# Cross attention maxima: two of thirteen key chunks reduced through the scores of their difference

### What is the reference?

```python
def _L0_xattn_ref(x, y, wq, bq, wk, bk, wv, bv, wo, bo):
    ...
    q = x @ wq.T + bq
    k = y @ wk.T + bk
    v = y @ wv.T + bv
    ...
    scale = 1.0 / jnp.sqrt(jnp.asarray(HEAD_DIM, x.dtype))
    score = jnp.einsum('bhqd,bhkd->bhqk', q, k) * scale
    attn = jax.nn.softmax(score, axis=-1)
    out = jnp.einsum('bhqk,bhkd->bhqd', attn, v)
    ...
    return out @ wo.T + bo
```

### What does the change do?

The chunks become 496 keys wide (the last 452), so 13 remain. For units 1 to 15 chunk 0 is replaced by a chunk of 496 keys, each the difference of a key of chunk 0 and the key of chunk 1, which is projected, split and stacked beside the others (GpSimd subtracts the contexts). With a and b the scores of chunks 0 and 1, max(a, b) = b + max(a - b, 0). In the four ticks at 8, 20, 32 and 44 TensorE computes a - b, and ScalarE, not VectorE, takes its positive part into SBUF (two ACTIVATEs of 128x496, between the exponentials). In the four ticks at 14, 26, 38 and 50 TensorE computes b, and VectorE adds the positive part and takes the maximum in one operation for each head (two of 128x496). The copy of the flipped maxima goes from VectorE to ScalarE, and the flip has no slot in the rotation of the two buffers any more.

```diff
@@ -58,6 +58,11 @@
 PROBS = 12
 EXPS = 2 * KT
 FLIP_AT = 2
+TICK = 496
+KW = KP + TICK
+DIFF_AT = (8, 20, 32, 44)
+PAIR_AT = (14, 26, 38, 50)
+FLIP_EXP = 4 * ((TICKS - AHEAD) // 2) + 2
 VSTEPS = -(-KT // 2)
 VCHUNKS = -(-VSTEPS * P // HALF)
 VTICKS = 4 * VCHUNKS
...
@@ -591,9 +597,11 @@
         def sb(name, shape, dt=F32):
             return m.sb("ca_" + name, shape, dt, ctx)
 
-        self.ks = [sb(f"ks{i}", [P, KP], BF16) for i in range(2)]
+        self.ks = [sb(f"ks{i}", [P, KW], BF16) for i in range(2)]
+        self.stage = sb("stage", [P, 2, TICK])
+        self.turned = m.sem("ca_turned")
...
@@ -637,7 +645,7 @@
 
 
 STACK = 16 * 2 * len(STACK_PARTS)
-KEY_CUTS = (0, 4, 8, 11, NC)
+KEY_CUTS = (0, 4, 8, 11, NC, NC + 1)
 CTX_CUTS = (0, 3, 6, 9, NC)
 EARLY_KEYS = 7
 SPLIT2 = HD * STACK_PARTS[0]
...
             pe.wait_ge(x.ctx_in[CTX_CUTS.index(i)], 16)
         before = [j for j in range(i) if self.bank(j) == self.bank(i)]
         if before:
             pe.wait_ge(self.k_top, before[-1] + 1)
         c, n = x.chunks[i]
-        m.nc.tensor.matmul(m.ps[:, self.bank(i), 0:n], x.wk[:], x.ctxT[:, c:c + n], start=True, stop=True).then_inc(self.k_ps, 1)
+        if i == NC:
+            pe.wait_ge(x.turned, 1)
+        keys = x.ctxT[:, c:c + n] if i < NC else x.stage[0:CD + 1, 0, :]
+        m.nc.tensor.matmul(m.ps[:, self.bank(i), 0:n], x.wk[:], keys, start=True, stop=True).then_inc(self.k_ps, 1)
 
     def top(self, act, i):
...
@@ -975,17 +988,33 @@
 
     def slot(u, n):
 
-        return u * TICKS + n + (u - 1 + (n >= FLIP_AT) if u else 0)
+        return u * TICKS + n
 
     def flip_slot(u):
-        return slot(u + 1, FLIP_AT) - 1 if u + 1 < NU else slot(u, TICKS - 1) + 1
+        return slot(u + 1, 0) if u + 1 < NU else slot(u, TICKS - 2)
 
     def score_bank(u, e):
         return LAST[e % 6] if u == NU - 1 else S[e % 3]
 
-    def bank_chunk(n):
-        c = n // 4
-        return c, c * HALF, min(HALF, KV - c * HALF)
+    def by_act(s):
+        return s >= TICKS and s % TICKS in DIFF_AT
+
+    def left_to_act(s):
+        u, n = divmod(s, TICKS)
+        return 0 if u == 0 else len(DIFF_AT) * (u - 1) + sum(i < n for i in DIFF_AT)
+
+    def reduced(s):
+
+        return s + 1 - left_to_act(s + 1)
+
+    def tile_of(u, n):
+
+        if u and n in DIFF_AT:
+            return NC, KP, TICK, DIFF_AT.index(n)
+        if u and n in PAIR_AT:
+            return 1, TICK, TICK, PAIR_AT.index(n)
+        c, qt = divmod(n if u == 0 else 8 + n - sum(i < n for i in DIFF_AT + PAIR_AT), 4)
+        return c, c * TICK, min(TICK, KV - c * TICK), qt
 
     def sync(sp):
...
@@ -1035,8 +1064,12 @@
                     pe.wait_ge((q_split, q_second)[u], (1, STACK)[u])
                 elif u % 2 == 0:
                     pe.wait_ge(q_stacked[g], STACK)
-            if s >= 2:
-                pe.wait_ge(max_done, s - 1)
+            if s >= 2 and by_act(s - 2):
+                pe.wait_ge(positive, 2 * left_to_act(s - 2) + 2)
+            elif s >= 2:
+                pe.wait_ge(max_done, reduced(s - 2))
+            if u and n == FLIP_AT:
+                pe.wait_ge(mt_ready, u)
             for h in range(2):
                 ins = nc.tensor.matmul(A[s % 2][:, h, 0:width],
                                        x.qs[64 * h:64 * h + SPLIT_ROWS, g, hf * HALF + qt * P:hf * HALF + (qt + 1) * P],
@@ -1045,10 +1078,10 @@
 
         def flip(u):
             s = flip_slot(u)
-            pe.wait_ge(max_done, s - 1)
+            pe.wait_ge(max_done, reduced(s))
             pe.wait_ge(hl_ready, u + 1)
             nc.tensor.transpose(A[s % 2][0:16, 0, 0:P // 2].bitcast(BF16), hl[:].rearrange("p a b c -> p (a b c)"),
-                                m.identb[:]).then_inc(max_ps, 1)
+                                m.identb[:]).then_inc(flip_ps, 1)
 
         def fold(u):
...
@@ -1066,8 +1099,8 @@
                 max_tick(u, n)
                 if u and n == FLIP_AT - 1:
                     flip(u - 1)
-                if u == NU - 1 and n == TICKS - 1:
-                    flip(u)
+            elif n == FLIP_AT - 1:
+                flip(u - 1)
             ticks += 1
 
         def score(u, t, h):
@@ -1076,7 +1109,7 @@
             if u == NU - 1 and e >= 6:
                 pe.wait_ge(probs, n - 5)
             elif u == NU - 1 and e >= 3:
-                pe.wait_ge(max_done, flip_slot(u) + 1)
+                pe.wait_ge(max_done, reduced(NU * TICKS - 1))
             elif n >= 3:
                 pe.wait_ge(probs, n - 2)
...
@@ -1144,7 +1177,7 @@
             next_tick()
             if n < KT:
                 value_tile(n)
...
-            if n % 5 == 1 and EARLY_KEYS + n // 5 < NC:
+            if n % 5 == 1 and EARLY_KEYS + n // 5 <= NC:
                 keys.project(pe, EARLY_KEYS + n // 5)
         for n in range(AHEAD):
             next_tick()
...
                                  ACT.Identity, **kw).then_inc(v_sb, 1)
 
         for i in range(n_v):
-            if EARLY_KEYS + i < NC:
+            if EARLY_KEYS + i <= NC:
                 keys.top(act, EARLY_KEYS + i)
                 keys.middle(act, EARLY_KEYS + i)
             value_rows(i)
+        def flip(u):
+            act.wait_ge(flip_ps, u + 1)
+            if u:
+                act.wait_ge(rows_in, 32 * u)
+            nc.scalar.activation(mt[:], A[flip_slot(u) % 2][0:16, 0, 0:P // 2].bitcast(BF16), ACT.Copy).then_inc(mt_ready, 1)
+
+        def positive_part(u, i, h):
+            s = slot(u, DIFF_AT[i])
+            if h == 0:
+                act.wait_ge(max_ps, s + 1)
+                if i:
+                    act.wait_ge(max_done, reduced(slot(u, PAIR_AT[i - 1])))
+                elif u > 1:
+                    act.wait_ge(max_done, reduced(slot(u - 1, PAIR_AT[-1])))
+            nc.scalar.activation(stage[:, h, :], A[s % 2][:, h, 0:TICK], ACT.Relu).then_inc(positive, 1)
+
+        parts = {2 * (n - AHEAD) + 1 + h: (i, h) for i, n in enumerate(DIFF_AT) for h in range(2)}
+        flip(0)
         for u in range(NU):
             for e in range(EXPS):
                 n = u * EXPS + e
@@ -1219,33 +1270,37 @@
                 nc.scalar.activation(x.prob[:, n % PROBS, :], score_bank(u, e), ACT.Exp, scale=scale).then_inc(probs, 1)
                 if u and e == 3:
                     sums(u - 1)
+                if u + 1 < NU and e in parts:
+                    positive_part(u + 1, *parts[e])
+                if u + 1 < NU and e == FLIP_EXP:
+                    flip(u + 1)
         sums(NU - 1)
         act.wait_ge(atr, 2)
         nc.scalar.activation(attT[:, HALF:NT], m.ps[:, 1, :], ACT.Copy).then_inc(acp[1], 1)
 
     def vector(dve):
         def max_tick(u, n):
-            g, hf, (c, lo, width), qt = u // 2, u % 2, bank_chunk(n), n % 4
+            g, hf, (c, lo, width, qt) = u // 2, u % 2, tile_of(u, n)
             s = slot(u, n)
             dve.wait_ge(max_ps, s + 1)
+            if u and n in PAIR_AT:
+                dve.wait_ge(positive, 2 * left_to_act(slot(u, DIFF_AT[qt])) + 2)
+                for h in range(2):
+                    ins = nc.vector.tensor_tensor_reduce(stage[:, h, :], A[s % 2][:, h, 0:width], stage[:, h, :], 1.0, -3.0e38,
+                                                         ALU.add, ALU.max, mx[:, u % 2, 4 * h + qt, c:c + 1])
+                ins.then_inc(max_done, 1)
+                return
             nc.vector.tensor_reduce(mx[:, u % 2].rearrange("p (h t) c -> p h t c", h=2)[:, :, qt, c:c + 1],
                                     A[s % 2][:, :, 0:width], AX.X, ALU.max).then_inc(max_done, 1)
 
         def maxima(u):
-            dve.wait_ge(max_done, slot(u, TICKS - 1) + 1)
-            m.dve(dve, nc.vector.tensor_reduce(top[:], mx[:, u % 2], AX.X, ALU.max))
+            dve.wait_ge(max_done, reduced(slot(u, TICKS - 1)))
+            if u:
+                dve.wait_ge(mt_ready, u)
+            m.dve(dve, nc.vector.tensor_reduce(top[:], mx[:, u % 2, :, min(u, 1):NC], AX.X, ALU.max))
             t2 = top[:].rearrange("p (h q) -> p h q", h=2)
             m.dve(dve, nc.vector.tensor_scalar(hl[:, :, 0, :], t2, -1.0, None, ALU.mult))
             nc.vector.scalar_tensor_tensor(hl[:, :, 1, :], t2, -1.0, hl[:, :, 0, :], ALU.mult, ALU.subtract).then_inc(hl_ready, 1)
-
-        def flip(u):
-            s = flip_slot(u)
-            dve.wait_ge(max_ps, s + 1)
-            if u:
-                dve.wait_ge(rows_in, 32 * u)
-            nc.vector.tensor_copy(mt[:], A[s % 2][0:16, 0, 0:P // 2].bitcast(BF16)).then_inc(mt_ready, 1)
-            dve.wait_ge(mt_ready, u + 1)
-            dve.sem_inc(max_done, 1)
 
         def fold(u):
             g, hf = u // 2, u % 2
@@ -1278,11 +1333,9 @@
             for n in range(TICKS):
                 if u == 0 and n in (6, 10):
                     split_queries((n - 6) // 4)
-                if u and n == FLIP_AT:
-                    flip(u - 1)
-                max_tick(u, n)
+                if not by_act(slot(u, n)):
+                    max_tick(u, n)
```

(37 more changed lines are left out.)

### Where does the old version spend its time?

The page is one execution under the profiler, slowest core; times in us unless marked ns, Lnnn a source line. Parts: engine busy times, 40 slices in busy tenths (PEclk is TensorE's granted clock), DMA queues, the critical chain, the costliest instruction groups (busy, mean ns, idle before and its releaser), DMA issues. The chain is left out here.

```text
span 1898.1 us, 27183 instructions
## 1 busy us (share of the span) xinstructions
PE 1757.6 (93%) x10114; PEld 519.4 (27%) x10114; DVE 1507.2 (79%) x1822; ACT 1174.3 (62%) x2109; POOL 273.4 (14%) x217
## 2 busy tenths in 40 slices
PE   6989999999999999999999997999679999999698
PEld 3332222222222222222222123334332222222333
DVE  6889999999999999999999856594575676763644
ACT  3328888888888888888888795663253323234322
POOL 2300000000000000000000010704233333337000
PEclk9659999999999999999999897999889999999699
DMA  4113020020010200201130002120100000000011
GB/s 100 21 16 46 1 27 2 1 28 1 10 19 1 28 1 1 28 1 12 16 79 1 1 1 79 35 76 1 45 1 1 1 1 1 1 20 1 1 31 31
DMA packets 23692, 36.39 MB, mean 19 GB/s; under 512 B 6508, under 2 KB 18382, under 8 KB 22783
## 3 DMA queue, kind: packets, MB, share of 16 engines
q1 hardware_dynamic: 23560, 34.65, 9.6%
HBM read 22.55 MB, written 0.52 MB: 12 GB/s over the span
## 5 line engine op out<-in xcount | busy, mean ns | idle before, releaser
L1231 DVE TENSOR_REDUCE at_mx_sb<-ps 128x2 f32<-128x1024 f32 (+1 forms) x832 | 945.6, 1181 | 60.5 <-PE ps L1041 50.1
L1219 ACT ACTIVATE ca_prob_sb<-ps 128x512 f32<-128x512 f32 x1632 | 844.3, 605 | 158.1 <-PE ps L1083 157.2
L1083 PE MATMUL ps<-ca_qs_sb,ca_ks_sb 50*128 50x512 bf16 x1632 | 454.8, 387 | 11.4 <-ACT ca_prob_sb L1219 4.0
L1096 PE MATMUL ps<-ca_prob_sb,ca_vs_sb 128*32 128x512 f32 x3264 | 446.5, 609 | 4.4 <-ACT ca_prob_sb L1219 3.4
L1041 PE MATMUL ps<-ca_ks_sb,ca_qs_sb 48*128 48x512 bf16 (+1 forms) x1664 | 328.3, 388 | 9.6 <-DVE at_mx_sb L1231 8.0
L1083 PEld LDWEIGHTS ps<-ca_qs_sb,ca_ks_sb 50*128 50x128 bf16 x1632 | 111.3, 94 | 505.1 <-ACT ca_prob_sb L1219 443.8
L2541 ACT ACTIVATE vl_prob_sb<-ps 128x1024 f32<-128x1024 f32 x104 | 104.8, 1008 | 226.8 <-PE ps L2436 218.6
L2553 DVE TENSOR_REDUCE vl_mx_sb<-ps 128x2 f32<-128x1024 f32 (+1 forms) x112 | 126.0, 1143 | 56.1 <-PE ps L2414 56.1
L2655 POOL TENSOR_TENSOR vl_total_sb<-vl_total_sb,vl_prob_sb 128x512 f32<-128x512 f32 x96 | 139.3, 1451 | 172.3 <-ACT vl_prob_sb L2541 172.3
L422 POOL PARTITION_ALL_REDUCE im_wsc_sb<-is_sums_sb x1 | 0.5, 491 | 978.2 <-DVE is_sums_sb L415 978.2
L1041 PEld LDWEIGHTS ps<-ca_ks_sb,ca_qs_sb 48*128 48x128 bf16 x1664 | 85.5, 94 | 157.3 <-DVE at_mx_sb L1231 138.9
(11 more groups left out here) (490 smaller groups left out, 1370.4 us busy)
## 6 DMA issues: line engine op xcount, KB each, us to landing
ca_ks_sb<-im_work_sb SPq DMA_DIRECT2D x14, 306.0 KB
mi_weights_sb<-m_w SPq DMA_DIRECT2D x16, 256.0 KB, 3.0
ca_ks_sb<-im_work_sb SPq DMA_DIRECT2D x14, 204.0 KB
im_work_sb<-ctx_T SPq DMA_DIRECT2D x1, 2401.5 KB, 13.1
mi_even_sb<-c_even SPq DMA_DIRECT2D x1, 2048.0 KB, 10.0
mi_anchors_sb<-c_odd SPq DMA_DIRECT2D x1, 2048.0 KB, 9.1
mi_anchors_sb<-c_odd_back SPq DMA_DIRECT2D x1, 2048.0 KB, 7.6
ca_ao_sb<-ctx_rows SPq DMA_DIRECT2D x3, 576.0 KB, 11.3
```

The lines of the kernel that those rows point to most:

```text
L1083: nc.tensor.matmul(score_bank(u, e), x.ks[g % 2][rows, t * P:(t + 1) * P], x.qs[rows, g, hf * HALF:(hf + 1) * HALF], start=True, stop=True ...
L1096: ins = nc.tensor.matmul(PV[32 * k:32 * k + 32, :], vs[:, v:v + 32], x.prob[:, (n0 + 2 * (t % 2) + h) % PROBS, :], start=t < 2, stop=t >= ...
L1219: nc.scalar.activation(x.prob[:, n % PROBS, :], score_bank(u, e), ACT.Exp, scale=scale).then_inc(probs, 1)
L1231: nc.vector.tensor_reduce(mx[:, u % 2].rearrange("p (h t) c -> p h t c", h=2)[:, :, qt, c:c + 1], A[s % 2][:, :, 0:width], AX.X, ALU.max). ...
```

### What were the times without the change?

| what | value |
|---|---|
| median of 3 runs | 1898.31 us (1897.92 to 1903.21) |
| profiled execution | 1899.86 us, span 1898.1 us |
| PE busy | 1757.6 us (93%) |
| DVE busy | 1507.2 us (79%) |
| ACT busy | 1174.3 us (62%) |
| POOL busy | 273.4 us (14%) |
| 500 to 800 us, of 300 | PE 290.27, DVE 283.14, ACT 253.14 us; granted TensorE clock 1.00 |

### Faster or slower?

Slower: a run takes 2.2% more time than it did.

The changed kernel takes 1944.38 us (median of 4 runs, 1938.97 to 1945.0) against 1900.76 us before in the same comparison: a ratio of 1.0215, 95% interval 1.0199 to 1.0231, so 2% slower. That is 8 us above the forecast of 1936 us and inside its range. Runs of both kernels come at two times some 5 us apart, so like against like the change costs about 41 us (1938.97 - 1897.92, or 1944.04 - 1903.21).

A forecast was written before the change was run, and what follows sets the result against it. The prediction took a loop of PE and ACT, 2.39 us per step, to bound the kernel, not DVE. Its sum was 1898 + 37 (positive parts) + 3 (fused steps) - 3 (flip) + 1 (chunk), about 1936 us, range 1905 to 1975 us.

The forecast's parts named there:

- Narrower reductions and fewer of them shorten nothing in an ordinary step: Ordinary step: a PE and ACT loop sets its 2.39 us; VectorE needs at most 2.33 us and waits for PE.
- the other way that the prediction allowed: Ordinary steps: reductions hold the loop, 3.5 us less VectorE time per unit gives a time toward 1850 us; chance of faster 0.15.
- The positive parts cost 60 x 0.62 = 37 us: Steps with two positive parts: ScalarE needs 2.06 + 0.95 us against 2.39, about 0.62 us too much, in 60 steps.
- The steps with the fused sum and maximum cost at most 6 us: Those 60 steps: VectorE needs 2.5 us against 2.39, at most 0.1 us each, partly absorbed; 3 us in the sum.
- the risk named upward: Fused operation at half an addition's pace: some 0.7 us more for each of its 60 steps' pairs, toward 1980 us.
- A flip without a slot returns 0.2 us per unit, some 3 us: Units' ends: the flip leaves VectorE and TensorE's tick behind it waits for no slot; may return some 3 us.
- One more key chunk costs 1 us: Ahead of the units: the extra key chunk costs about 1 us.

### Why was the prediction right, and which terms were off?

The main cause: ScalarE, not VectorE, is on the loop that sets the time of a step, and the change takes work from VectorE, where it was worth nothing in an ordinary step, and gives it to ScalarE, where all of it beyond the idle time is paid. The positive parts make 60 steps 0.52 us longer, 31 us of the 41. Two activations of the same size put into the kernel before, whose output nobody read, brought the same 2.91 us steps and 1931.7 us against 1900.64; the changed kernel with its positive parts moved to VectorE had all these steps back at 2.39 us and took 1920.63 us against 1944.38.

1. *"Narrower reductions and fewer of them shorten nothing in an ordinary step"*, since the step is the loop of first score, its exponential, the fourth score that waits for it, and the values. Right, and shown: with every reduction of the kernel before cut to half its columns, VectorE idled for 1.10 us per step and the step stayed at 2.39 us; the 27 us that this kernel gained (1873.72 against 1900.64) lie at the units' ends and ahead of the first steps. So the other way that the prediction allowed, reductions that hold the loop and a time toward 1850 us, falls. What could mislead is VectorE's busy share of 94% (283.14 of 300 us) and its row of reductions without a gap: the reductions came at the loop's pace, two in 2.39 us.

2. *The positive parts cost 60 x 0.62 = 37 us.* The mechanism was right, the size too large: 0.52 us, 31 us. The sum took a step's four exponentials as 2.06 us, from the first start to the last end, and added 0.95 us for the two positive parts. But an activation starts before the one ahead of it has ended: in a row they start 0.46 to 0.49 us apart. So the first exponential of the next step starts 2.85 us behind this step's (627.89 - 625.04), 0.46 us later than at a pace of 2.39. In the middle of a row it also takes 0.66 us, in place of 0.60 behind a gap. The fourth score, which waits for its end, comes 0.46 + 0.06 = 0.52 us later. That first exponential before and after:

```profile
601.92 0.60 ACT L1219 ACTIVATE ca_prob_sb<-ps 128x512 f32<-128x512 f32 x1 [0.33 <-PE ps L1083]
```

```profile
627.89 0.66 ACT L1270 ACTIVATE ca_prob_sb<-ps 128x512 f32<-128x512 f32 x1
```

The positive parts brought no table load either: ScalarE loaded a table once for all 1632 exponentials with 120 positive parts among them. The Trainium skill says in "ScalarE: Activation LUTs", section "Table sets: the hidden batching unit", that cheap functions such as relu are in every set, and the trace agrees.

3. *The steps with the fused sum and maximum cost at most 6 us.* They cost nothing: 2.39 us each. Two fused operations take 1.20 us, about the time of a reduction. The estimate of 0.69 us for each came from single additions with a gap around them; two in a row start 0.60 us apart. A fused operation at half an addition's pace, the risk named upward, did not come.

4. *A flip without a slot returns 0.2 us per unit, some 3 us.* This step failed. The flip's step grew from 3.40 to 3.87 us, and the units' ends cost 5.5 us in all, because the even chunks took away the short reductions that had stood at a unit's end (0.70 us each): VectorE reaches the maxima later, and TensorE, which stands before the flip, waits 1.37 us in place of 0.89. The prediction looked at the flip and not at the widths ahead of it. With the last chunk's reductions cut to the old width the wait was 0.97 us, the step 3.47 us, and the kernel took 1930.3 us. Even then the flip's step and the short step at the unit's end take 3.47 + 1.91 us, beside 3.40 + 1.99 before: the flip without a slot returned nothing.

5. *A cost that the prediction did not have:* in five of the units TensorE's clock fell behind that longer wait. Granted clock and busy time by windows of the changed kernel, at an end of that kind (the columns are span, busy us of PE, PEld, DVE, ACT and POOL with counts, granted clock, DMA share, GB/s):

```profile
728.00:731.00 3.00, 2.93 (x23) 0.69 (x18) 2.63 (x7) 2.60 (x6) 0.00 (x0) 1.00 0.00 0
731.00:734.00 3.00, 1.63 (x12) 0.34 (x10) 2.45 (x4) 1.91 (x5) 0.00 (x0) 0.85 0.00 0
734.00:737.00 3.00, 3.00 (x20) 0.70 (x16) 1.31 (x2) 1.74 (x4) 0.00 (x0) 0.58 0.03 7
737.00:740.00 3.00, 3.00 (x27) 0.58 (x19) 2.86 (x3) 1.65 (x4) 0.00 (x0) 1.00 0.00 0
```

TensorE was idle for 1.37 us, then ran at the lower of its two levels, 1.2 GHz, until about 737 us, and the value matmuls took 1.78 us in place of 1.06. Such a unit is 1.2 us longer, 6 us in all. With the wait at 0.97 us it happened in none of fourteen units; with the positive parts moved to VectorE, where the wait is 1.37 us too, in twelve. What decides it at 1.37 us is open. The Trainium skill has the two levels, in "TensorE: Matmul & The Clock Gate", section "What's actually happening": the clock is passed on according to how busy the engine has lately been. The rows agree, and the same wait did not always end so: in nine units it cost nothing more.

6. *One more key chunk costs 1 us.* The stretch from the first tick to unit 0's third step, where its work stands, grew by 4.4 us (88.6 to 93.0). The parts of the late chunk go through ScalarE ahead of the value rows, and TensorE, in its own order, waits for those. The timeline of the changed kernel:

```profile
109.41 0.58 ACT L686 ACTIVATE im_work_sb<-ps 128x496 bf16<-128x496 f32 x1
...
110.12 1.12 POOL L701 TENSOR_TENSOR ca_prob_sb<-ca_prob_sb,im_work_sb 128x496 f32<-128x496 f32 x1 [6.99 <-ACT ca_prob_sb L685]
111.27 0.62 ACT L692 ACTIVATE im_work_sb<-ca_prob_sb 128x496 bf16<-128x496 f32 x1 [1.29 <-POOL ca_prob_sb L701]
111.79 1.07 ACT L1236 ACTIVATE ca_vs_sb<-ps 128x512 f32<-128x512 f32 x2
...
112.43 0.80 PE L1161 MATMUL ps<-ca_wv_sb,ca_ao_sb 97*128 97x128 f32 x2 [3.01 <-ACT ca_vs_sb L1236]
```

The wait is 3.0 us, and the chunk's own projection takes 1.8 us at the lower clock of that phase (granted clock 0.56 from 60 to 160 us). That these two make up the 4.4 us was read from the trace and not tried in a run.

7. *A gain that the prediction did not have:* 5.2 us in the last four steps of unit 14 and the first of unit 15. Before, TensorE's last flip stood right behind the last tick and waited 1.87 us for the maxima, and the granted clock was 0.81 and 0.68 in 1070 to 1080 and 1080 to 1090 us; after, the flip comes a step later and waits 0.78 us, and the clock reads 1.00 over the end of that unit. The three kernels with the moved flip take 10.1 to 10.5 us for these five steps, the kernel before, and with idle activations put into it, 15.7 us. With all reductions of the kernel before cut to half, its flip unmoved, the wait was 1.33 us, the clock stayed at 1.00 and the five steps took 11.3 us: which suggests that most of the gain goes with the shorter wait and the clock; no run moved the flip alone. From unit 15's start to the end of the span the two profiles differ by another 3.6 us (811.9 before, 808.3 after), but that stretch takes 812.1 and 810.2 us in the two other kernels with the change and 809.5 and 810.4 in the two others without it, so no effect of the change shows there.

From the first tick on the forecast had 38 us, and the two profiles show 38.5, or about 42 without the last difference named, beside the 41 of the run times: too much for the positive parts (37 for 31) and the fused steps (3 for 0), too little for the units' ends (-3 for 5.5), the clock (0 for 6.0) and the chunk (1 for 4.4), and nothing for unit 14 (0 for -5.2). So the time is near the forecast partly by luck, because errors cancelled; of the 8 us between 1936 and 1944 us the profiles show 5.6 ahead of the first tick, whose cause is open.

### What carries over to other kernels?

Before work is moved off an engine that is busy all the time, follow one period of the timeline and ask which start waits for which end; an engine whose operations keep exactly the pace of such a loop is not proved to set it, and cutting its work in half is a quick test. Idle time on the engine that receives work is the gap per period, here 0.46 us (2.39 less four starts 0.48 apart), and what went beyond it was paid in full here, with three score buffers; no run tried more of them. Uneven tiles at the end of a unit can be of use: short ones there shortened the wait for the unit's result, from 1.37 to 0.97 us.

### What had not been expected of the hardware

The same idle time of 1.37 us of TensorE at a unit's end let the granted clock fall in five units of the changed kernel and not in nine others of it, and in twelve of fourteen with its positive parts moved to VectorE; 0.97 us and 0.89 us did so in none. In the opening stage the same four matmuls took 1.03 us in the profile before and 1.89 us after (18.43 and 18.94 us), while the granted clock reads 1.00 in both; the 5.6 us ahead of the first tick arise between 17 and 31 us, where all of TensorE's work goes at about half pace for longer in the profile after, and their cause stays open.
